# A network of eight layers on one core: the decay of the delta-rule attention computed earlier in each pass

### Which function is being tuned?

```python
q = _conv_silu(x @ Wq, conv_q).reshape(b, t, H, DH)
k = _conv_silu(x @ Wk, conv_k).reshape(b, t, H, DH)
v = _conv_silu(x @ Wv, conv_v).reshape(b, t, H, DH)
g_raw = (x @ Wfa @ Wfb).reshape(b, t, H, DH) + dt_bias.reshape(H, DH)
g = -jnp.exp(A_log)[None, None, :, None] * _softplus_stable(g_raw)   # log1p(exp(clip(x, -20, 20)))
beta = jax.nn.sigmoid(x @ Wb)
qf = _l2norm(q) * DH ** (-0.5)
kf = _l2norm(k)

def step(state, inp):
    q_i, k_i, v_i, g_i, b_i = inp
    state = state * jnp.exp(g_i)[..., None]
    inner = jnp.einsum('bhk,bhkv->bhv', k_i, state)
    state = state + jnp.einsum('bhk,bhkv->bhkv', b_i[..., None] * k_i, v_i - inner)
    o_i = jnp.einsum('bhk,bhkv->bhv', q_i, state)
    return (state, o_i)
...
g_out = (x @ Wga @ Wgb).reshape(b, t, H, DH)
o = o * rstd * norm_w * jax.nn.sigmoid(g_out)
return o.reshape(b, t, KD) @ Wo
```

### Which lines change?

ScalarE's part of the decay moves up: after `exp_decay` come `one_plus`, `log_decay` and, behind the square of the output, `inverse`; the table set that holds both exp and ln is loaded by name. `u` now lies in `t3` in place of `cv[1]`. VectorE's three corrections stand in levels 2 and 3, the taps one or two places later. `decays`, `log_sum` and `root` run right after `copy_x(5)`. TensorE does the transposes of the values (`f.values`) after the tail's sums and `last_x`, and `last_dt` ahead of `ahead.project(0)`. GpSimd scales the key's row of level 0 last.

```diff
-        inv_u, u_sb = v_in, cv[1]
+        inv_u, u_sb = v_in, t3
...
             def exp_decay():
+                nc.scalar.preload_act_table_set(LN_EXP)
                 act.wait_ge(m.clipped, at(m.clipped, 1))
...
                 act.wait_ge(m.conv_ready, at(m.conv_ready, i + 1))
+                if i == 2:
+                    act.wait_ge(m.corr, at(m.corr, 2))
...
             def square():
                 act.wait_ge(m.silu_ready, at(m.silu_ready, 2))
+                act.wait_ge(m.corr, at(m.corr, 1))
...
             def one_plus():
                 act.wait_ge(m.e_ready, at(m.e_ready, 1))
-                act.wait_ge(m.silu_ready, at(m.silu_ready, 2))
+                if turn.index:
+                    act.wait_ge(m.rows_ready, at(m.rows_ready, 0))
...
             def log_decay():
                 act.wait_ge(m.u_ready, at(m.u_ready, 1))
+                if turn.index:
+                    act.wait_ge(n.final_scaled, at(n.final_scaled, 0))
...
             def inverse():
                 act.wait_ge(m.log_u, at(m.log_u, 1))
-                act.wait_ge(m.vt_in_sb, at(m.vt_in_sb, 1))
+                if turn.index:
+                    act.wait_ge(m.vt_in_sb, at(m.vt_in_sb, 0))
...
             pool.wait_ge(m.decay_ready, at(m.decay_ready, 1))
-            pool.wait_ge(m.rows_ready, at(m.rows_ready, 1))
-            scale_rows(nc.gpsimd, o, 0, 0, n.first_scaled)
             pool.wait_ge(n.g_clear, at(n.g_clear, 1))
             widen_columns(step, o, 0)
             pool.wait_ge(m.silu_ready, at(m.silu_ready, 3))
             scale_rows(nc.gpsimd, o, 0, 1, n.first_scaled)
+            pool.wait_ge(m.rows_ready, at(m.rows_ready, 1))
+            scale_rows(nc.gpsimd, o, 0, 0, n.first_scaled)
...
             t_times_x(5)
-            f.values()
             tail.square_sums()
             last_x()
+            f.values()
+            last_dt()
             pe.wait_ge(m.vt_in_sb, at(m.vt_in_sb, 1))
             ahead.project(0)
-            last_dt()
...
             f.exp_decay()
+            f.one_plus()
+            f.log_decay()
             tail.square(0)
+            f.inverse()
             f.silu(0)
             copy_x(2)
             f.project()
             copy_x(3)
             f.silu(1)
             f.square()
-            f.one_plus()
             copy_x(4)
             tail.square(1)
             f.silu(2)
             copy_x(5)
+            nc.scalar.preload_act_table_set(LN_EXP)
+            f.decays()
             f.log_sum()
-            f.log_decay()
-            f.q_square()
+            f.root()
...
             f.values()
+            copy_x(B_LEVELS, upper)
             tail.log()
-            f.inverse()
-            copy_x(B_LEVELS, upper)
-            f.root()
             tail.root()
-            f.decays()
+            f.q_square()
             ahead.project(0)
...
-            act.wait_ge(m.corr, at(m.corr, 1))
-            act.wait_ge(m.log_u, at(m.log_u, 1))
             ahead.project(1)
...
             rows(3)
+            f.corr(0)
             tail.gate(0)
             f.tap(1, 0)
-            f.tap(1, 1)
+            f.corr(1)
             masks(3)
             rows(4)
             update(2)
             tail.right_side()
-            f.tap(1, 2)
+            f.corr(2)
+            f.tap(1, 1)
             masks(4)
             rows(5)
             update(3)
             tail.inner(1)
-            f.tap(2, 0)
+            f.tap(1, 2)
             masks(5)
             rows(6)
             update(4)
-            f.corr(0)
+            f.tap(2, 0)
             f.tap(2, 1)
             f.tap(2, 2)
             tail.with_query()
             tail.gate(1)
             last_masks()
             update(5)
-            f.corr(1)
-            f.corr(2)
             f.a_row()
+            f.column()
             tail.scale()
-            f.column()
```

More of the change, by code:

```diff
@@ L2454, in _ @@
                 f.clip()
+                for i in range(3):
+                    f.corr(i)
                 for i, j in product(range(3), range(CONV - 1)):
                     f.tap(i, j)
-                for i in range(3):
-                    f.corr(i)
                 f.a_row()
```

### What does the profiler show before the change?

The page is one execution under the profiler, slowest core; times in us unless marked ns, Lnnn a source line. Parts: engine busy times, 40 slices in busy tenths (PEclk is TensorE's granted clock), DMA queues, the critical chain, the costliest instruction groups (busy, mean ns, idle before and its releaser), DMA issues. The chain is left out here.

```text
span 6015.6 us, 123712 instructions
## 1 busy us (share of the span) xinstructions
PE 5320.9 (88%) x52428; PEld 3517.7 (58%) x52428; DVE 3373.6 (56%) x4652; ACT 2733.7 (45%) x5057; POOL 2236.8 (37%) x1391
## 2 busy tenths in 40 slices
PE   6888699855899599999999999998999987889999
PEld 4777466543666267676676766765444355554444
DVE  5555445334554388888888888885222166662221
ACT  3222454444444455666656566564111166661111
POOL 4555100001000077777777777774222200002222
PEclk8999799977899799999999999998999988889999
DMA  0000000000000000000000000001111100011111
GB/s 28 2 2 3 31 1 1 17 0 30 1 1 1 17 26 21 22 18 24 19 19 25 18 25 19 18 26 75 46 39 39 37 1 0 0 74 46 40 39 46
DMA packets 60902, 134.88 MB, mean 22 GB/s; under 512 B 12055, under 2 KB 25623, under 8 KB 59131
## 3 DMA queue, kind: packets, MB, share of 16 engines
q1 hardware_dynamic: 60410, 127.73, 6.4%
HBM read 125.20 MB, written 2.50 MB: 21 GB/s over the span
## 5 line engine op out<-in xcount | busy, mean ns | idle before, releaser
L607 PE MATMUL ps<-moe_xn_all,moe_w 128*128 128x512 f32 x1792 | 810.5, 595 | 0.0
L720 DVE TENSOR_TENSOR moe_h<-moe_silu,ps 128x512 f32<-128x512 f32 x224 | 154.1, 688 | 936.0 <-ACT moe_silu L662 929.0
L607 PEld LDWEIGHTS ps<-moe_xn_all,moe_w 128*128 128x128 f32 x1792 | 341.2, 191 | 424.1 <-issue 423.5
L1818 DVE SCALAR_TENSOR_TENSOR kda_cv<-kda_pre,kda_w_front,kda_cv 128x1024 f32<-128x1024 f32 x298 | 586.5, 1969 | 4.2 <-ACT kda_cv L1738 1.7
L662 ACT ACTIVATE moe_silu<-ps 128x512 f32<-128x512 f32 x224 | 133.8, 597 | 986.6 <-PE ps L607 986.5
L563 POOL TENSOR_TENSOR moe_h<-moe_h,moe_cb 128x512 f32<-128x512 f32 x176 | 233.9, 1329 | 696.1 <-DVE moe_h L720 696.1
L2021 POOL TENSOR_TENSOR kda_g<-kda_g,kda_f 128x512 f32<-128x512 f32 x225 | 478.7, 2128 | 15.0
L617 PE MATMUL ps<-moe_h,moe_w 128*128 128x512 f32 x896 | 420.4, 592 | 0.0
L1700 PE MATMUL ps<-kda_xn_all,kda_w_front 128*128 128x512 f32 x808 | 372.9, 605 | 27.2 <-DMA kda_w_front<-in_Kw 24.9
L2050 POOL TENSOR_TENSOR kda_cols<-kda_col,kda_g 128x512 f32<-128x512 f32 x192 | 381.8, 1988 | 17.1 <-POOL kda_f L2027 1.7
L2118 PE MATMUL ps<-kda_x_sb,kda_t 64*64 64x32 f32 x5120 | 310.2, 220 | 41.2 <-ACT kda_x_sb L2197 41.2
(11 more groups left out here) (503 smaller groups left out, 12211.5 us busy)
## 6 DMA issues: line engine op xcount, KB each, us to landing
kda_col<-kda_beta SPq DMA_DIRECT2D x34, 512.0 KB, 3.9
moe_w<-in_Mw SPq DMA_DIRECT2D x6, 2816.0 KB, 20.1
moe_cb<-kda_beta SPq DMA_DIRECT2D x64, 256.0 KB, 3.1
kda_w_front<-in_Kw SPq DMA_DIRECT2D x34, 455.0 KB, 4.2
moe_cb<-kda_beta SPq DMA_DIRECT2D x32, 224.0 KB, 2.9
kda_w_out<-in_Kw SPq DMA_DIRECT2D x32, 192.5 KB, 2.4
moe_cb<-kda_beta SPq DMA_DIRECT2D x32, 192.0 KB, 2.8
moe_cb<-kda_beta SPq DMA_DIRECT2D x32, 160.0 KB, 2.6
```

The costliest lines, as they stand in the source:

```text
L607: last = nc.tensor.matmul(ps_gu[u % 2][r], w13[:, k, i, r], n.xn[:, k, cols(c)], start=k == 0, stop=k == KD - 1)
L1818: ins = nc.vector.scalar_tensor_tensor(cv[i % 2][:], pre[i % 2][:, :, j:j + SEQ], w_vec(w, K_CONV + i * CONV + j), cv[i % 2][:], ALU.mult, ...
```

### What were the times without the change?

| | before |
| --- | --- |
| time, median of 3 | 6007.23 us (6001.35 to 6009.71) |
| the profiled execution | 6017.39 us, span 6015.6 us |
| PE / DVE / ACT / POOL busy, whole span | 88% / 56% / 45% / 37% |
| 500 us inside the passes (3000 to 3500): PE busy | 470.48 us |
| the same: PE weight loads busy | 344.44 us |
| the same: DVE busy | 426.05 us |
| the same: ACT busy | 312.71 us |
| the same: POOL busy | 381.99 us |
| the same: granted TensorE clock | 0.99 |

### What did the forecast say?

TensorE, busy 470.5 of every 500 us, was taken as the bound; 3.6 us of added costs against 1.5 and perhaps 1 us of gains gave about +1.1 us a pass, 32 times +35 us: 6042 us, between 5950 and 6105.

### Did it help?

New time over old: 1.031, so slower.

With the change the kernel took 6195.57 us (median of 4 runs, 6188.37 to 6200.92), against 6008.47 us before in the same series. The ratio is 1.031, with a 95% interval of 1.0298 to 1.0322: slower by 187 us, or 5.8 us for each of the 32 passes.

A forecast was written before the change was run, and what follows sets the result against it.

The forecast's parts named there:

- the gains at the end are off TensorE's path: End of a pass: VectorE's 7.6 us and GpSimd's 11.7 us waits go, but TensorE runs projections and the output product there.
- The residual's wait goes, 1.5 us a pass: End of a pass: TensorE's wait for the residual, 1.7 us at most, was expected to go, counted as 1.5 us gained.
- The levels, about 2 us less 0.5 of slack: Levels 2 and 3: some 2 us more VectorE work between two levels reaches TensorE, less about 0.5 us of slack.
- ScalarE's longer sequence costs 0.5 us ahead of its second copy: ScalarE's longer exp, log and inverse sequence, ahead of its second copy, was to cost about 0.5 us more a pass.
- The last product's wait behind the transposes, 1.6 us: TensorE's new order: the last product waits for two ScalarE copies, about 1.6 us, where a projection covered them.
- Taps that meet less of GpSimd's work, 1 us: VectorE's taps: meeting less of GpSimd's work was to give back perhaps 1 us a pass.
- The strongest way to the other side: GpSimd clears VectorE's way, quicker taps let levels absorb corrections, residual's wait goes: 5960 us; faster by over 0.2%: chance 0.36.

### Why was the prediction wrong?

The prediction was +35 us, to 6042 us; the kernel became 187 us slower, 6195.6 us.

**The main cause.** TensorE is busy for 94% of each pass before, so a wait put into its path lengthens the pass. The change put in four, of 0.9, 1.3, up to 2.5 and 1.8 us a pass, and took away the residual's; behind the last two most passes have a stretch at half clock (1.2 in place of 2.4 GHz). Of the 189 us that the passes grew by, TensorE was idle for 92 and took longer over the same products for 97. The largest part, 96 of the 187 us, is TensorE's own new order at the end of a pass: the last product right behind the transposes of the values, which waits 1.8 us for ScalarE's two copies, and then project(0), eight matmuls that take 5.4 us in place of 3.6 at a granted clock of 0.68. With only this order put back the kernel took 6099.8 us, and that projection 3.7 us at clock 1.00. The second part is ScalarE's list: it works in order, and the late tap (1, 2), the last of the second convolution, held that convolution's `silu(1)` for 6.8 us and with it ScalarE's copy of the product of level 4 ("the copy of x"), for which TensorE waited 2.5 us. With that copy moved ahead as well the kernel took 6073.7 us, 26 us less. The remaining 61 to 65 us (6073.7 against the 6012.5 and 6008.5 of the kernel before in the two series) were not taken apart by a run: no kernel with both edits had the corrections out of the levels again, or `decays` back behind `log_sum`. The trace with both edits shows 40 us more of waits than before (for VectorE's two updates, 2.1 us a pass, and for `log_sum`, behind which `decays` stood before, 1.5 us in place of 0.4, less the residual's wait) and 20 us of longer products, with TensorE at half clock for 109 us in place of 53.

**That the gains at the end are off TensorE's path** was right. VectorE's 7.6 us of waiting for the inverse and GpSimd's 11.7 us for the decay both went, and the end of a pass, from project(1) on, became shorter only by the residual's 1.8 us. VectorE's work of a pass fell from 53.3 us (426.05 of 500 us, in passes of 62.5) to 49.8 (365.82 of 500, in passes of 68.1), which bought nothing.

**The residual's wait goes, 1.5 us a pass**: right, 1.8 us between the output product and the next gate.

**The levels, about 2 us less 0.5 of slack**: right in place and near in size. The two products came 0.75 and 1.4 us later, 2.1 us in all against the 1.5 us of the sum, and a run with TensorE's order and the taps back in their old places and the corrections in the levels showed the same two waits to 0.01 us.

**ScalarE's longer sequence costs 0.5 us ahead of its second copy**: wrong. Level 2 began 0.4 us earlier than before, and the projection that stands ahead of it covers ScalarE's three added operations (1.06 us each).

**The last product's wait behind the transposes, 1.6 us**: right in size (1.8 us, or 1.5 net of a gap that went), but the new order took 96 us, 3.0 us a pass, about twice that, by the next point.

**Where it failed, first: durations were taken as fixed.** The sum added waits and left TensorE's products at their lengths of before. TensorE was granted 1.2 GHz for 270 us of the passes instead of 53. Half of these 216 us is 108 us; the starts of TensorE's products show 1.6 us twice a pass, or 103 us, and its busy time for the same products grew by 97 us. That is about half of the whole loss, and no term of the prediction held it. The Trainium skill ("TensorE: Matmul & The Clock Gate", section "Terms") gives the penalty of a throttled time as about that time times (1 - K/N), with 4/8 for half rate. By it the estimate is 108 us here; the trace, with its 97 us, is near it.

**Second: a delay was followed through one engine only.** "Some 2 us more of VectorE's work between two levels reaches TensorE" looked at the update that TensorE reads from VectorE. It did not ask who else waits for a tap that is handed on. `silu(1)` does, and the copy for TensorE stands behind it. With only three taps moved later, on the kernel before, the kernel took 6163.9 us, 151 us more, with nothing added to VectorE; with the copy ahead of the silu as well it took 6108.5 us, 95 us more. In the changed kernel the same lateness took only 22 to 26 us: moving the copy ahead of the silu made TensorE 2.9 us a pass earlier at level 5, and later waits and the half clock behind them took most of it back (with that copy moved in the changed kernel and nothing else, the kernel took 6171.9 us, 24 us less, and 270 us at 1.2 GHz became 317).

**Taps that meet less of GpSimd's work, 1 us**: the taps became shorter, but the gain did not reach TensorE. The mean tap fell from 1988 to 1582 ns, three of them behind `update(4)` took 3.9 us in 14 of the 32 passes, where two took 4.3 us before, and TensorE's wait for the copy of x in level 5 went in most passes. But there TensorE came later, by the half clock ahead of it. With the copy for level 4 moved ahead, so that TensorE was on time, the same three taps took 5.5 us in 30 of 32 passes and the wait was back at 1.2 us, against 1.3 before: a gain of 0.1 us in place of 1. In the levels, too, GpSimd was at work: the second correction, which took 1226 ns at the end of the pass, took 2188 ns there.

**The strongest way to the other side**, the levels absorbing the corrections, did not come about in any run: in every kernel with the corrections in the levels the first product of level 4 starts 31.7 us into the pass, 1.7 us later than before.

### What carries over to other kernels?

When an operation is handed on to a later place, list every engine that waits for it, and on each of these everything that stands behind that wait in its list: the price is at the operation there that the busiest engine needs. On an engine that is 94% busy with matmuls, ask of a wait also whether half clock may follow it: in this kernel 1.8 us of waiting took another 1.6 us, while 1.3 to 1.7 us of waiting elsewhere in the pass took nothing more. And an engine's idle time is worth taking away only where the engine that sets the pace waits for it.

### What did the runs show of the hardware?

- Waits of TensorE of 1.8 and 2.5 us, in passes in which it is otherwise dense, were followed by granted clocks of 0.68 and 0.57 over later products: eight matmuls of 128x512 in 5.4 us in place of 3.6, and `y_of(1)`, 16 matmuls of 128x128, in 3.3 us in place of 1.9. Shorter waits did it at times: in the kernel before a wait of 1.3 us was followed by half clock in 14 of 32 passes, and another of 1.3 to 1.7 us in none. Taking one wait away could leave the clock no better: with one of ScalarE's copies moved ahead and the wait for it gone, the total at half clock rose from 270 to 317 us, and the clock fell at later products.
- VectorE's operations with both inputs in SBUF took from 1.2 to 2.5 us, longer where one of GpSimd's had begun first and was still running. Two pairs of the timeline of the kernel after:

```profile
3023.80 2.14 POOL L2058 TENSOR_TENSOR kda_cols<-kda_col,kda_g 128x512 f32<-128x512 f32 x1
...
3024.83 2.19 DVE L1864 TENSOR_TENSOR kda_t<-kda_t,kda_v_in 128x1024 f32<-128x1024 f32 x1
...
3056.72 1.22 DVE L1878 SCALAR_TENSOR_TENSOR kda_col<-kda_aq_rows,kda_col 128x1024 f32<-128x1024 f32 x1
3056.77 2.53 POOL L2015 TENSOR_TENSOR kda_rows<-kda_aq_rows,kda_f 128x512 f32<-128x512 f32 x1 [1.17 <-DVE kda_aq_rows L1872]
```

In the first, GpSimd's operation ends at 3025.94 and VectorE's, begun within it, 1.08 us later, at 3027.02. In the second VectorE begins 0.05 us ahead and takes its 1.22 us, and GpSimd's takes 2.53 us (the same operation took 1.50 us elsewhere in that pass). The Trainium skill ("SBUF — State Buffer", section "SBUF: two separate sides") says that whichever of two such operations starts first holds the port pair that the engines share, for its whole instruction; both pairs agree.
